# A wavelet-gated 1x1 convolution with layer norm on one core: five up-sampling segments, q made in the y banks, and 1/sigma spread for two tiles at a time

## The chip, the cores and the metric

The kernel runs on one core of a Trainium2 chip. The metric is the device time of one execution in microseconds. The five engines of the core work at once: TensorE (PE in the rows, with its weight loads as PEld), VectorE (DVE), ScalarE (ACT), GpSimd (POOL) and SyncE (SP). SP and POOL here only start DMA transfers. The granted TensorE clock in the rows is a share of 2.4 GHz; its other level is 1.2 GHz.

## The reference, cut to what matters

```
aW, dW = dwt_last(x)                      # db4 filters along the columns, every second sample: 512 -> 259
u_LH = high-pass along the rows of aW     # 259 x 259
u_HL = low-pass along the rows of dW
gm   = sqrt(u_LH**2 + u_HL**2 + 1e-8);   g = 1 / (1 + gm**2 / 0.1**2)
u_k  = x + up(g * u_LH) + up(g * u_HL)    # up: linear resize 259x259 -> 512x512
y    = einsum('bchw,oc->bohw', u_k, conv_w) + conv_b
t    = (y - mean over channels) / sqrt(var over channels + 1e-5) * ln_w + ln_b
out  = relu(t)
```

x is 2 x 64 x 512 x 512 in float32, 128 images of 512 x 512. The two gated detail images are added before the resize, since it is linear, so one image m = g*(u_LH + u_HL) of 259 x 259 goes from the first half of the work to the second.

## The kernel before

**Stage one** goes image by image. PE multiplies an image by the band matrices of the filters, first along the rows ("h", `h_part`, L492, four banks), then, after ACT and DVE have copied h out, along the columns ("w", `w_part`, L503, four banks). Every product is cut into an upper half (contraction rows 0 to 63) and a lower half (rows 64 to 127), which add into the same bank. A step of PE's loop has 32 places n; place n issues the upper part n (places 0 to 15: h of the next image; 16 to 31: w of this one) and the lower part n - LAGS, so that the two halves of the array work side by side. A group of 8 lower parts waits until the same 8 upper parts are done (L532). LAGS is 9. Four lower parts finish a bank: h bank q is done with lower part 4q+3.

Around that stands a ring of waits. DVE's step (`step` in its block) is: copy h bank 0 (L866), gate of an older image (L890), energies (L883), copy h bank 2, the rest of the gate, fold. ACT's step is: copy of w, squares (L741), copy h bank 1 (L723), log (L749, which waits for the energies), copy h bank 3 (L723), exp, copy of w. PE's place 8 of the next image (h bank 2) waits until h banks 2 and 3 are copied, and its place 0 for banks 0 and 1. SP loads image i when h of image i-2 is done, half by half, and stores m of older images.

A part of the last rows of every image (x_last, six transfers, L346) is computed after the 128 images. Before image 1, SP's queue holds all constants (ten transfers), and before image 2 these six.

**Stage two** makes the output in 65 steps of 8 tiles; a tile is a pair of output rows of one batch entry, 128 partitions (2 rows x 64 channels) x 512 columns. Tiles go two at a time, k and k+1. For such a pair PE does

- `conv_m` (L619): the 1x1 convolution of m with the row weights of the resize folded in, for each of 6 column segments and 2 tiles; result q in banks 0 and 1, three segments each. ACT copies bank 0 to q_sb (L810), DVE bank 1 (L986).
- `conv_x` (L639): the convolution of x into the two y banks (four y banks, 2 to 5).
- `up` (L654): the column resize of q, added into the y banks, segment by segment.
- `variances` (L669): for 4 tiles at once, every second pair, the mean over channels of y squared, 512 columns, into one bank (6).
- `spread` (L680): for one tile, 1/sigma of an older tile (LAG = 14 tiles back) spread over the channels, 512 columns, into one bank (7).

In matmul counts, each float32 matmul shows as two instructions in the trace; those of `spread` (float32r) as one.

ACT makes y squared (L816) and the scaled copy of y (L820) of each tile, and once per step the log and exp of the variances (L828, L830). DVE makes the product with 1/sigma (`normalise`, L1032) and the relu (L979) of each tile, once per step the Newton step for 1/sigma (L992 to L1020, 512 columns each) and the row weights (L972). POOL stores the rows (L442).

Each engine takes its instructions in the written order. The trips of PE, ACT and DVE over the tiles are written out by hand: on PE a pair is [variances] - conv_m(k+2) - spread - conv_x(k) - up(k) - spread. DVE's trip begins with the copy of q for tile k+2, then at the third tile of a step (`at == 2`) reads the variances (`read_variance`, L992), then normalises tile k-14, and so on. PE's first `variances` of a step overwrites the bank that `read_variance` reads and waits for it (var_done); in the order before it stands two pairs behind that read.

Of the kernel before, what the change touches and what calls it, by code (L numbers as in the profile page):

```python
# [38 lines left out]
LAGS = 9  # L39
# [5 lines left out]
SEG = [(0, 86), (86, 86), (172, 85), (257, 85), (342, 85), (427, 85)]  # L45
SEGLOW = [0, 42, 86, 129, 172, L - MB]
# [11 lines left out]
VB = 4  # L58
LOW = P // VB // 2
# [79 lines left out]
def selectors():  # L139

    p = np.arange(P)
    mean = np.zeros((P, TPS // VB, P // VB), np.float32)
    spread = np.zeros((P, TPS, P), np.float32)
    for v in range(TPS // VB):
        for at in (0, LOW):
            mean[p, v, at + 2 * v + p // C] = 1.0 / C  # L150
    for t in range(TPS):
        for at in (0, LOW):
            spread[at + P // VB * (t % VB) + 2 * (t // VB) + p // C, t, p] = 1.0
    minus_low = -(p % (P // VB) >= LOW).astype(np.float32)[:, None]
    return mean, spread, minus_low


def build(nc, x, conv_wt, conv_b, ln_w, ln_b, c_bands, c_up, c_rows, c_mean, c_spread, c_low, out):
# [7 lines left out]
    with ExitStack() as ctx:  # L166
# [12 lines left out]
        mean_sel = sb("mean_sel", [P, TPS // VB, P // VB])  # L179
# [24 lines left out]
        q_sb = sb("q_sb", [P, 2, 2, 3, P])  # L204
        y_sq = sb("y_sq", [P, 2 * VB, W])
# [23 lines left out]
        var = sb("var", [P, W])  # L229
        lvar = sb("lvar", [P, W])  # L230
        r_try = sb("r_try", [P, W])
        vr = sb("vr", [P, W])
        vrr = sb("vrr", [P, W])
        rstd = sb("rstd", [P, W])
        r_hi = sb("r_hi", [P, W], F32R)
        r_parts = sb("r_parts", [P, 2, W], F32R)
# [49 lines left out]
        bc_done = sem("bc_done")  # L286
# [17 lines left out]
        def q_bank(h):  # L304
            return banks[:, h, 0:3 * P].rearrange("p (s m) -> p s m", s=3)

        def y_bank(t):
            return banks[:, 2 + t % 4, :]

        v_bank = banks[:, 6, :]  # L310
# [4 lines left out]
        bc_bank = banks[:, 7, :]  # L315
# [3 lines left out]
        def _(sp):  # L319
# [5 lines left out]
            for h in range(2):  # L325
                load_image(0, 0, h)
            sp.dma_start(sums[:].rearrange("p q f s n -> p (q f s n)"), c_bands[:, nb:nb + ns]).then_inc(sums_in, 16)
            for dst, src in ((up_w[:], c_up), (rows_f[:], c_rows),
                             (mean_sel[:], c_mean), (spread_in, c_spread), (minus_low[:], c_low)):
                sp.dma_start(dst, src).then_inc(const_in, 16)  # L330

            sp.dma_start(w_t[:], bass.AP(conv_wt.tensor, 0, [[0, 2], [C, C], [1, C]])).then_inc(const_in, 16)
            for col, src in ((b_col, conv_b), (lnw_col, ln_w), (lnb_col, ln_b)):
                sp.dma_start(col[:], bass.AP(src.tensor, 0, [[0, 2], [1, C], [1, 1]])).then_inc(const_in, 16)
            sp.dma_start(b_rows[:], bass.AP(conv_b.tensor, 0, [[0, P], [1, C]])).then_inc(const_in, 16)

            sp.wait_ge(cleared, 1)
            sp.dma_start(m_dram[:, 0, :], zero_row[:]).then_inc(pads_out, 16)
            sp.dma_start(m_dram[:, MPAD - 1, :], zero_row[:]).then_inc(pads_out, 16)

            for h in range(2):
                load_image(1, 1, h)
            sp.wait_ge(ready, WREADY)
            sp.dma_start(tail_band[:], c_bands[0:TP, nb + ns:]).then_inc(tail_in, 16)
            for r in range(TROWS):
                sp.dma_start(x_last[r * TIMG:(r + 1) * TIMG], x_tail[:, :, H - TROWS + r, :]).then_inc(tail_in, 16)  # L346
# [17 lines left out]
            for i in range(PB, 2 * XB):  # L364
                image(0, i, store=i >= M_LAG)
            with sp.Fori(2, NIMG // XB) as p:
                for k in range(XB):
                    image(p, k)
# [24 lines left out]
            for i in range(NIMG - M_LAG, NIMG):  # L393
                store_m(i, i % 2)
            sp.wait_ge(h_done, NB * (NIMG + NTAIL))
            for t in range(TPS):
                load_x(0, 0, t)
            sp.wait_ge(w_done, 4 * (NIMG + NTAIL))
            for t in range(TPS):
                load_x(1, 1, t)  # L400
            for u in range(2):
# [71 lines left out]
        def _(pe):  # L473
# [133 lines left out]
            def conv_m(p, k):  # L607
# [7 lines left out]
                for h in range(2):  # L615
                    for s in range(3):
                        low = SEGLOW[3 * h + s]
                        for t in range(2):
                            last = nc.tensor.matmul(q_bank(h)[MB * t:MB * t + MB, s, :],  # L619
# [5 lines left out]
            def conv_x_ready(p, k):  # L625
# [4 lines left out]
                if not (isinstance(p, int) and p == 0 and k < 4):  # L630
                    pe.wait_ge(y_copied, 2 * TPS * p + k - 2)
# [11 lines left out]
            def up_ready(p, k):  # L643

                for copied in q_copied:
                    pe.wait_ge(copied, TPS * p + k // 2 + 1)

            def up(k):

                for s, (w0, n) in enumerate(SEG):  # L650
                    for g in range(2):
                        for t in range(2):
                            rows = slice(t * MB, t * MB + MB)
                            last = nc.tensor.matmul(y_bank(k + t)[g * C:(g + 1) * C, w0:w0 + n],  # L654
                                                    q_sb[rows, k // 2 % 2, s // 3, s % 3, g * C:(g + 1) * C],
# [5 lines left out]
            def variances(p, k):  # L661

                u, v = (k % (2 * TPS)) // TPS, k % TPS // VB
# [3 lines left out]
                for t in range(VB):  # L667
                    rows = slice(P // VB * t, P // VB * (t + 1))
                    last = nc.tensor.matmul(v_bank[rows, :], mean_sel[:, v, :], y_sq[:, (k + t) % (2 * VB), :],  # L669
                                            start=(v == 0), stop=(v == TPS // VB - 1))  # L670
                last.then_inc(v_done, 1)

            def spread(p, k, first=False):

                u, t = (k % (2 * TPS)) // TPS, k % TPS
                if t == 0:
                    pe.wait_ge(r_done, 2 * p + k // TPS + 1)
                if not (first and k < 1):
                    pe.wait_ge(norm_done, 2 * TPS * p + k)
                nc.tensor.matmul(bc_bank, spread_sel[:, t, :], r_parts[:, u, :],  # L680
                                 start=True, stop=True).then_inc(bc_done, 1)

            def trip(p, first=False, last=False):
                tiles = TPS if last else 2 * TPS
                for k in range(0, tiles, 2):
                    if k % VB == 2 and not (first and k == 2):
                        variances(p, k - 2 - VB)
                    conv_x_ready(p, k)
                    up_ready(p, k)
                    if not (last and k == tiles - 2):  # L690
                        conv_m(p, k + 2)
                    if not (first and k < LAG):
                        spread(p, k - LAG, first)
                    conv_x(k)
                    up(k)
                    if not (first and k < LAG):
                        spread(p, k + 1 - LAG, first)
# [9 lines left out]
            variances(TRIPS, TPS - VB)  # L707
            for k in range(TPS - LAG, TPS):
                spread(TRIPS, k)
# [3 lines left out]
        def _(act):  # L713
# [92 lines left out]
            def copy_q(p, k):  # L806
# [3 lines left out]
                nc.scalar.copy(q_sb[:, k // 2 % 2, 0], q_bank(0)).then_inc(q_copied[0], 1)  # L810

            def square_y(p, k):
                act.wait_ge(y_done, 2 * TPS * p + k + 1)
                if k % VB == 0 and not (isinstance(p, int) and p == 0 and k < 2 * VB):
                    act.wait_ge(v_done, 2 * TPS // VB * p + k // VB - 1)
                nc.scalar.activation(y_sq[:, k % (2 * VB), :], y_bank(k), ACT.Square, bias=b_cent[:]  # L816
# [6 lines left out]
            def first_rsqrt(n, u, first):  # L823

                act.wait_ge(v_done, TPS // VB * n + TPS // VB)
# [6 lines left out]
            def trip(p, first=False, last=False):  # L832
                tiles = TPS if last else 2 * TPS
                for k in range(tiles):
                    if k % 2 == 0 and not (last and k == tiles - 2):
# [274 lines left out]
```

## Time and profile before

| what | value |
|---|---|
| median of 3 runs | 1982.58 us (1981.89 to 1990.95) |
| the profiled execution's own time | 1983.96 us |
| its span | 1982.3 us |
| mean granted TensorE clock | 0.979 |
| PE busy | 1885.4 us (95%) |
| DVE busy, ACT busy | 1499.3 us (76%), 1421.4 us (72%) |
| DMA moved | 514.42 MB, mean 260 GB/s |

Stage one runs from the start to about 696 us, stage two from there to about 1944 us, and the last 14 tiles and their stores to the end. The page gives shares over the whole span; which wait ends last is a question for each stage by itself, so the rows below are taken stage by stage. PE's matmuls overlap, and their ends are modelled: the time of a group of matmuls is best read from the start of it to the start of what follows.

### The profile page before, as it was taken

The page shows a single profiled execution, that of the slowest core. Times are in us where ns is not written, and L with a number is a line of the kernel's source. Part 1 is how long each engine was busy: PE and PEld are TensorE (multiplying, and loading weights), DVE is VectorE, ACT ScalarE, POOL GpSimd, SP SyncE. Part 2 cuts the span into 40 slices and gives each one's busy share as a digit, 9 for nine tenths or more (in the row PEclk, how much of TensorE's full clock was granted, in tenths as well). Part 3 has the DMA queues.
Part 4 walks back from the last instruction along what each step waited for, and adds up shares of the span by engine and source line. Part 5 has one row for each costly group of instructions (what it writes and reads, how often), then busy time and mean ns, then how long its engine had stood idle before and what let it go on. Part 6 is the DMA issues. An engine that isn't in the chain of part 4 may idle for free.

```text
span 1982.3 us, 134048 instructions
## 1 busy us (share of the span) xinstructions
PE 1885.4 (95%) x55256; PEld 1398.0 (71%) x55256; DVE 1499.3 (76%) x2804; ACT 1421.4 (72%) x2341; POOL 573.0 (29%) x1054
## 2 busy tenths in 40 slices
PE   4899999999999789999999999999999999999994
PEld 4899999999999756666666666666666666666661
DVE  1688888888888637787777777777777777777776
ACT  1788888888888657677676777767767677776772
POOL 0000000000000004444544444444444444445444
PEclk8899999999999989999999999999999999999996
DMA  8688888888888588888888888888889888888864
GB/s 185 200 270 274 276 271 275 276 271 273 276 273 272 142 211 257 281 275 273 277 272 281 272 268 286 269 276 278 277 268 277 278 273 282 273 270 273 281 202 120
DMA packets 285567, 514.42 MB, mean 260 GB/s; under 512 B 36696, under 2 KB 200792, under 8 KB 285528
## 3 DMA queue, kind: packets, MB, share of 16 engines
q1 hardware_dynamic: 235320, 377.36, 63.9%
q0 software_dynamic: 50208, 136.52, 19.9%
q8 instruction: 27, 0.44, 0.1%
q14 instruction: 12, 0.10, 0.0%
HBM read 343.07 MB, written 170.66 MB: 259 GB/s over the span
## 4 chain that ended last, share of the span: by engine, by line
PE 66%; DMA 13%; issue 12%; DVE 4%; POOL 2%; SPq 1%; POOLq 1%; DVEq 0%; ACT 0%
PE banks L492 17%; PE banks L503 14%; DMA out_dram<-z 11%; PE banks L619 11%; PE banks L639 8%; PE banks L654 7%; PE banks L680 6%; PE banks L669 4%; POOL out_dram L442 2%; DVE z L979 1%; DVE z L1032 1%; DMA y<-in_x_dram 1%; DVE vr L999 1%; POOLq L442 1%; DMA m_rows<-m_scratch 1%
## 5 line engine op out<-in xcount | busy, mean ns | idle before, releaser
L442 POOL DMA_DIRECT2D out_dram<-z x1038 | 566.8, 547 | 708.3 <-DVE z L979 445.6
L816 ACT ACTIVATE y_sq<-banks,b_cent 128x512 f32<-128x512 f32 x520 | 357.9, 688 | 250.7 <-PE banks L654 250.7
L503 PE MATMUL banks<-sums,x_rows 64*64 64x70 f32 x16384 | 514.0, 224 | 16.7 <-issue 16.7
L492 PE MATMUL banks<-bands,y 64*64 64x70 f32 x16384 | 489.7, 225 | 30.5 <-issue 21.6
L492 PEld LDWEIGHTS banks<-bands,y 64*64 64x64 f32 x16384 | 460.8, 134 | 48.6 <-issue 38.7
L503 PEld LDWEIGHTS banks<-sums,x_rows 64*64 64x64 f32 x16384 | 467.5, 132 | 22.3 <-issue 17.7
L619 PEld LDWEIGHTS banks<-w_rows,m_rows 128*64 128x64 f32 x6240 | 338.9, 138 | 151.2 <-issue 151.0
L1032 DVE TENSOR_TENSOR z<-banks,y 128x512 f32<-128x512 f32 x520 | 357.4, 687 | 116.3 <-PE banks L680 86.8
L619 PE MATMUL banks<-w_rows,m_rows 128*64 128x128 f32 x6240 | 401.9, 278 | 12.3 <-DVE w_rows L972 7.4
L820 ACT ACTIVATE y<-banks,b_scaled,lnw_col 128x512 f32<-128x512 f32 x520 | 403.2, 775 | 0.0
L654 PEld LDWEIGHTS banks<-up_w,q_sb 64*64 64x64 f32 x12480 | 274.2, 133 | 144.8 <-issue 144.8
L639 PE MATMUL banks<-x_rows,w_cent 64*64 64x512 f32 x2080 | 284.9, 618 | 0.0
L680 PE MATMUL banks<-r_parts,spread_sel 128*128 128x512 f32 x520 | 264.0, 508 | 18.6 <-DVE z L1032 14.9
L654 PE MATMUL banks<-up_w,q_sb 64*64 64x85 f32 (+1 forms) x12480 | 279.4, 234 | 0.0
L979 DVE TENSOR_SCALAR z<-z,lnb_col 128x512 f32<-128x512 f32 x520 | 252.3, 485 | 28.8
L866 DVE COPY x_rows<-banks 128x512 f32<-128x512 f32 x260 | 178.5, 686 | 122.9 <-PE banks L492 117.2
L986 DVE COPY q_sb<-banks 128x384 f32<-128x384 f32 x260 | 144.6, 556 | 158.5 <-PE banks L619 158.5
L810 ACT COPY q_sb<-banks 128x384 f32<-128x384 f32 x260 | 124.7, 480 | 126.2 <-PE banks L619 126.2
L429 POOL DMA_DIRECT2D m_scratch<-m_out x12 | 6.0, 510 | 692.2 <-DVE m_out L904 692.2
L723 ACT COPY x_rows<-banks 128x512 f32<-128x512 f32 x260 | 150.4, 578 | 36.4 <-PE banks L492 31.1
L680 PEld LDWEIGHTS banks<-r_parts,spread_sel 128*128 128x128 f32 x520 | 98.1, 189 | 102.9 <-DVE z L1032 45.1
L732 ACT COPY z<-banks 128x524 f32<-128x524 f32 x260 | 141.5, 595 | 23.7 <-PE banks L503 22.9
(39 smaller groups left out, 1361.1 us busy)
## 6 DMA issues: line engine op xcount, KB each, us to landing
x_rows<-in_x_dram SPq DMA_DIRECT2D x526, 256.0 KB, 5.3
out_dram<-z POOLq DMA_DIRECT2D x1038, 128.0 KB, 5.2
y<-in_x_dram SPq DMA_DIRECT2D x256, 512.0 KB, 4.3
m_rows<-m_scratch SPq DMA_DIRECT2D x260, 259.0 KB, 5.4
m_scratch<-m_out SPq DMA_DIRECT2D x128, 259.0 KB, 4.3
sums<-in_bands_dram SPq DMA_DIRECT2D x1, 536.0 KB, 6.4
x_rows<-in_spread_dram SPq DMA_DIRECT2D x1, 512.0 KB
m_scratch<-m_out POOLq DMA_DIRECT2D x12, 32.4 KB, 7.0
```

What stands on the lines that cost most here:

```text
L442: pool.dma_start(out[b, :, bass.ds(low + g, 1), :].rearrange("c h w -> c (h w)"), z[g * C:(g + 1) * C, u if r >= 0 else 1 - u, t, :]).then ...
L492: last = nc.tensor.matmul(h_bank(q)[HB * c:HB * c + HB, :, HB * k + at:HB * k + at + n], x_in[rows, s, k, P * q + HB * c:P * q + HB * c + HB],
L503: last = nc.tensor.matmul(w_bank(v)[HB * c:HB * c + HB, :, HB * (k // 2) + at:HB * (k // 2) + at + QW], hfilt[rows, s % 2, q, 1 - f, P * b ...
L619: last = nc.tensor.matmul(q_bank(h)[MB * t:MB * t + MB, s, :], m_rows[:, u, b, r + t, low:low + MB], w_rows[:, u, 2 * (r + t):2 * (r + t) ...
L639: nc.tensor.matmul(y_bank(k + t)[g * C:(g + 1) * C, :], w_cent[rows, :], x_rows[rows, u, b, r // 2, g, :], start=True, stop=False, skip_gr ...
L654: last = nc.tensor.matmul(y_bank(k + t)[g * C:(g + 1) * C, w0:w0 + n], q_sb[rows, k // 2 % 2, s // 3, s % 3, g * C:(g + 1) * C], up_w[rows ...
L680: nc.tensor.matmul(bc_bank, spread_sel[:, t, :], r_parts[:, u, :], start=True, stop=True).then_inc(bc_done, 1)
L816: nc.scalar.activation(y_sq[:, k % (2 * VB), :], y_bank(k), ACT.Square, bias=b_cent[:]).then_inc(ysq_done, 1)
L820: nc.scalar.activation(y[:, k // TPS, k % TPS, :], y_bank(k), ACT.Identity, scale=lnw_col[:], bias=b_scaled[:]).then_inc(y_copied, 1)
L866: nc.vector.tensor_copy(hfilt[:, s % 2, q].rearrange("p f n -> p (f n)")[:, 0:n], banks[:, q, 0:n]).then_inc(h_copied[q], 1)
L979: nc.vector.tensor_scalar(zt, zt, lnb_col[:], 0.0, ALU.add, ALU.max).then_inc(relu_done[k % TPS // RG], 16)
L1032: nc.vector.tensor_tensor(z_tile(k), bc_bank, y[:, k2 // TPS, k2 % TPS, :], ALU.mult).then_inc(norm_done, 1)
```

## The change

In stage one LAGS goes from 9 to 12. SP's queue gets another order: images 0 and 1 and the filter sums first, then two constants behind each of images 2 to 6, the padding rows behind image 7, the tail's band behind image 9, and one of the six transfers of x_last behind each of images 10 to 15. DVE's work on the constants moves behind its first 8 image steps. Between the stages SP loads the first x rows ahead of the last three stores of m.

In stage two there are 5 column segments in place of 6. q is written to the y banks of its own pair, three segments in the one and two in the other, so `conv_m` waits until ACT has copied y out of them, and `conv_x` until q is copied out. The order on PE becomes conv_x(k) - up(k) - conv_m(k+2) - spread, first part - variances(k-2) - spread, second part. `variances` takes two tiles, in two parts of 256 columns, on four quarters of one bank, with every pair. `spread` makes two tiles in two parts: each part is two matmuls of 64 contraction rows and 256 columns, one for each tile, in two banks (6 and 7); the second part waits for the first. The bank's other 256 columns are no longer needed, so the Newton step has 256 columns in place of 512. ACT takes both tiles of a pair, then the log and exp, then the copy of q.

```diff
-LAGS = 9
+LAGS = 12
-SEG = [(0, 86), (86, 86), (172, 85), (257, 85), (342, 85), (427, 85)]
+SEG = [(0, 103), (103, 103), (206, 102), (308, 102), (410, 102)]
+QSEGS = [(0, 3), (3, 5)]
+CHUNKS = 2
+CW = W // CHUNKS
         def y_bank(t):
-            return banks[:, 2 + t % 4, :]
+            return banks[:, t % 4, :]
+        def q_bank(k, h):
+            n = QSEGS[h][1] - QSEGS[h][0]
+            return banks[:, (k + h) % 4, 0:n * P].rearrange("p (s m) -> p s m", s=n)
...
                 for h in range(2):
+                    if not (isinstance(p, int) and p == 0 and k < 4):
+                        pe.wait_ge(y_copied, 2 * TPS * p + k - 3 + h)
...
             def variances(p, k):
-                pe.wait_ge(ysq_done, 2 * TPS * p + k + VB)
-                if v == 0 and not (isinstance(p, int) and p == 0 and k < TPS):
+                pe.wait_ge(ysq_done, 2 * TPS * p + k + 2)
+                if k % TPS == 0 and not (isinstance(p, int) and p == 0 and k < TPS):
                     pe.wait_ge(var_done, 2 * p + k // TPS)
...
-                if not (first and k < 1):
-                    pe.wait_ge(norm_done, 2 * TPS * p + k)
-                nc.tensor.matmul(bc_bank, spread_sel[:, t, :], r_parts[:, u, :],
-                                 start=True, stop=True).then_inc(bc_done, 1)
+                if part == 0:
+                    ...
+                    if not (first and k < 2):
+                        pe.wait_ge(norm_done, 2 * TPS * p + k)
+                else:
+                    pe.wait_ge(half_spread, 2 * TPS * p + k + 2)
+                for r in range(2):
+                    rows, tile = slice(HB * r, HB * r + HB), r ^ part
+                    nc.tensor.matmul(bc_bank(tile)[:, CW * r:CW * r + CW], spread_sel[rows, t + tile, :],
+                                     r_parts[rows, u, :], start=True, stop=True, skip_group_check=True
+                                     ).then_inc(bc_done[tile] if part else half_spread, 1)
```

On PE, in the last trip of stage two, this is what stands around a step's first `variances` before (L619 is conv_m, L680 spread, L639 conv_x, L654 up, L669 variances):

```order
L619 MATMUL banks<-w_rows,m_rows 64x128 [waits q_copied0,q_copied1,y_copied,xr_landed01]
L619 MATMUL banks<-w_rows,m_rows 64x128 x11
L680 MATMUL banks<-r_parts,spread_sel 128x512 [waits norm_done]
L639 MATMUL banks<-x_rows,w_cent 64x512 x4
L654 MATMUL banks<-up_w,q_sb 64x86 x8
L654 MATMUL banks<-up_w,q_sb 64x85 x16
L680 MATMUL banks<-r_parts,spread_sel 128x512 [waits norm_done]
L669 MATMUL banks<-y_sq,mean_sel 32x512 [waits var_done,ysq_done]
L669 MATMUL banks<-y_sq,mean_sel 32x512 x3
```

And this is the same place of the changed program (L641 is conv_m, L705 spread, L687 variances, L662 conv_x, L672 up):

```order
L641 MATMUL banks<-w_rows,m_rows 64x128 [waits y_copied,mr_landed01]
L641 MATMUL banks<-w_rows,m_rows 64x128 x5
L641 MATMUL banks<-w_rows,m_rows 64x128 [waits y_copied]
L641 MATMUL banks<-w_rows,m_rows 64x128 x3
L705 MATMUL banks<-r_parts,spread_sel 128x256 [waits norm_done]
L705 MATMUL banks<-r_parts,spread_sel 128x256
L687 MATMUL banks<-y_sq,mean_sel 32x256 [waits var_done,ysq_done]
L687 MATMUL banks<-y_sq,mean_sel 32x256 x3
L705 MATMUL banks<-r_parts,spread_sel 128x256 [waits half_spread]
L705 MATMUL banks<-r_parts,spread_sel 128x256
L662 MATMUL banks<-x_rows,w_cent 64x512 [waits q_copied1,xr_landed01,q_copied0]
L662 MATMUL banks<-x_rows,w_cent 64x512 x3
```

The wait for var_done now stands directly behind the `conv_m` of its own pair, with half a spread between, and `conv_x` behind it waits for the copies of q.

On DVE, in the changed program at the same place, the read of the variances (L1021) stands behind the copy of that pair's q (L1015):

```order
L1015 COPY q_sb<-banks 128x256 [waits y_done,q_done1]
L1021 TENSOR_SCALAR var<-banks 128x256 [waits vr_done,lvar_done]
L1062 TENSOR_TENSOR z<-banks,y 128x512 [waits z_stored010,z_stored110,y_copied,bc_done0]
L1028 TENSOR_TENSOR vr<-var,r_try 128x256 [waits var_done,rtry_done]
L1031 SCALAR_TENSOR_TENSOR vrr<-vr,r_try 128x256 [waits vr_done]
```

This order of DVE is that of before; only the columns are fewer. The first of PE's waits above is thus for an instruction that itself stands behind q_done1 of the same pair.

On SP, the head of the queue before (L322 loads half an image, L346 the tail's rows):

```order
L322 DMA y<-in_x_dram 128x4x256 x2
L327 DMA sums<-in_bands_dram 128x1072
...
L338 DMA m_scratch<-zero_row 128x259
L339 DMA m_scratch<-zero_row 128x259
L322 DMA y<-in_x_dram 128x4x256 x2
L344 DMA tail_band<-in_bands_dram 96x96
L346 DMA x_rows<-in_x_dram 16x8x512 x6
L322 DMA y<-in_x_dram 128x4x256 x11
```

The same of the changed program (L328 loads half an image, L344 a constant):

```order
L328 DMA y<-in_x_dram 128x4x256 x4
L334 DMA sums<-in_bands_dram 128x1072
L328 DMA y<-in_x_dram 128x4x256 x2
L344 DMA up_w<-in_up_dram 128x512
L344 DMA rows_f<-in_rows_dram 128x520
L328 DMA y<-in_x_dram 128x4x256 x2
L344 DMA mean_sel<-in_mean_dram 128x128
```

Image 1 moves ahead of the constants, and image 2 ahead of them too; the tail's rows are moved from before image 2 to behind image 10.

## Rows read from the trace of the kernel before

**Rows 1.** Windows: us; PE, PEld, DVE, ACT, POOL busy (instructions); PEclk; DMA share; GB/s.
```profile
20.00:30.00 10.00, 6.75 (x211) 6.58 (x215) 1.38 (x2) 1.17 (x2) 0.00 (x0) 1.00 1.08 119
...
200.00:400.00 200.00, 196.27 (x10667) 189.00 (x10660) 169.58 (x333) 173.85 (x292) 0.00 (x0) 1.00 0.86 274
...
1200.00:1400.00 200.00, 199.39 (x3609) 125.65 (x3610) 155.54 (x283) 141.18 (x232) 91.28 (x167) 1.00 0.87 276
```

**Rows 2.** Timeline of PE, stage two: start us, us, what, [idle before].
```profile
1203.55 1.53 PE L619 MATMUL banks<-w_rows,m_rows 128*64 128x128 f32 x24
1205.01 0.50 PE L680 MATMUL banks<-r_parts,spread_sel 128*128 128x512 f32 x1
1205.44 1.09 PE L639 MATMUL banks<-x_rows,w_cent 64*64 64x512 f32 x8
1206.35 1.07 PE L654 MATMUL banks<-up_w,q_sb 64*64 64x86 f32 x48
1207.36 0.50 PE L680 MATMUL banks<-r_parts,spread_sel 128*128 128x512 f32 x1
1207.79 1.53 PE L619 MATMUL banks<-w_rows,m_rows 128*64 128x128 f32 x24
1209.41 0.51 PE L680 MATMUL banks<-r_parts,spread_sel 128*128 128x512 f32 x1
...
1212.23 1.06 PE L669 MATMUL banks<-y_sq,mean_sel 128*32 128x512 f32 x8
1213.23 1.53 PE L619 MATMUL banks<-w_rows,m_rows 128*64 128x128 f32 x24
...
1933.79 1.53 PE L619 MATMUL banks<-w_rows,m_rows 128*64 128x128 f32 x24
```

**Rows 3.** Timeline of DVE, stage two: copy of q, read of the variances.
```profile
1205.22 0.56 DVE L986 COPY q_sb<-banks 128x384 f32<-128x384 f32 x1 [0.82 <-PE banks L619]
1205.74 0.69 DVE L992 TENSOR_SCALAR var<-banks 128x512 f32<-128x512 f32 x1
```

**Rows 4.** Groups by line: a DVE operation of 256 columns; busy us, mean ns.
```profile
L902 DVE TENSOR_TENSOR m_out<-scaled,rec 128x256 f32<-128x256 f32 x130 | 55.5, 427 | 12.7
```

**Rows 5.** Timeline of PE, stage one, around places 8 and 17 of a step.
```profile
303.57 0.32 PE L503 MATMUL banks<-sums,x_rows 64*64 64x70 f32 x4
303.86 0.28 PE L492 MATMUL banks<-bands,y 64*64 64x70 f32 x2
...
304.01 1.12 PE L492 MATMUL banks<-bands,y 64*64 64x70 f32 x54
...
305.11 0.22 PE L503 MATMUL banks<-sums,x_rows 64*64 64x70 f32 x2
305.26 0.28 PE L492 MATMUL banks<-bands,y 64*64 64x70 f32 x2
```

**Rows 6.** Timeline of ACT and DVE, stage one, the ring of one image.
```profile
303.04 0.57 ACT L723 COPY x_rows<-banks 128x512 f32<-128x512 f32 x1
...
304.95 0.69 DVE L866 COPY x_rows<-banks 128x512 f32<-128x512 f32 x1 [0.40 <-PE banks L492]
...
306.36 0.71 DVE L883 TENSOR_TENSOR z<-y_sq 128x524 f32<-128x524 f32 x1
...
307.10 0.73 ACT L749 ACTIVATE z<-z,gate_one 128x524 f32<-128x524 f32 x1 [0.52 <-DVE z L883]
307.74 0.57 ACT L723 COPY x_rows<-banks 128x512 f32<-128x512 f32 x1
```

**Rows 7.** Timeline of DVE at the start: first copies of images 0 and 6.
```profile
8.97 0.69 DVE L866 COPY x_rows<-banks 128x512 f32<-128x512 f32 x1 [7.62 <-PE banks L492]
...
73.88 0.69 DVE L866 COPY x_rows<-banks 128x512 f32<-128x512 f32 x1 [0.51 <-PE banks L492]
```

**Rows 8.** Timeline of PE between the stages: the third conv_m.
```profile
709.17 2.83 PE L619 MATMUL banks<-w_rows,m_rows 128*64 128x128 f32 x24 [3.56 <-DMA m_rows<-m_scratch]
```

**Rows 9.** Timeline of PE at the end: one of the last 14 spreads.
```profile
1952.11 0.80 PE L680 MATMUL banks<-r_parts,spread_sel 128*128 128x512 f32 x1 [0.78 <-DVE z L1032]
```

More of the change, by code:

```diff
@@ L397, in _ @@
                 load_x(0, 0, t)
+            for i in range(NIMG - 3, NIMG - 1):
+                store_m(i, i % 2)
             sp.wait_ge(w_done, 4 * (NIMG + NTAIL))
@@ L685, in trip @@
                 for k in range(0, tiles, 2):
-                    if k % VB == 2 and not (first and k == 2):
-                        variances(p, k - 2 - VB)
                     conv_x_ready(p, k)
-                    up_ready(p, k)
+                    conv_x(k)
+                    up(k)
                     if not (last and k == tiles - 2):
@@ L692, in trip @@
                     if not (first and k < LAG):
-                        spread(p, k - LAG, first)
-                    conv_x(k)
-                    up(k)
+                        spread(p, k - LAG, 0, first)
+                    if not (first and k == 0):
+                        variances(p, k - 2)
                     if not (first and k < LAG):
-                        spread(p, k + 1 - LAG, first)
+                        spread(p, k - LAG, 1, first)
             pe.wait_ge(ready, WREADY)
@@ L706, in _ @@
             trip(TRIPS, last=True)
-            variances(TRIPS, TPS - VB)
-            for k in range(TPS - LAG, TPS):
-                spread(TRIPS, k)
+            variances(TRIPS, TPS - 2)
+            for k in range(TPS - LAG, TPS, 2):
+                for part in range(2):
+                    spread(TRIPS, k, part)
         @block.scalar
@@ L833, in trip @@
                 tiles = TPS if last else 2 * TPS
[L834 to L836 removed]
+                for k in range(0, tiles, 2):
+                    for t in (k - 2, k - 1):
+                        if t >= 0:
+                            square_y(p, t)
+                        elif not first:
+                            square_y(p - 1, 2 * TPS + t)
                     if k % TPS == 2 and not (first and k == 2):
                         first_rsqrt(2 * p + k // TPS - 1, 1 - k // TPS, first)
[L839 to L842 removed]
+                    if not (last and k == tiles - 2):
+                        copy_q(p, k + 2)
             act.wait_ge(ready, WREADY)
@@ L931, in _ @@
                 copy_h(0, 0, q)
+            for s in range(2 * XB):
+                step(s // XB, s % XB)
             dve.wait_ge(const_in, 16 * NCONST)
@@ L943, in _ @@
             nc.vector.tensor_tensor(b_scaled[:], b_cent[:], lnw_col[:], ALU.mult).then_inc(ready, 1)
-            for s in range(XB):
-                step(0, s)
-            with dve.Fori(1, last) as p:
+            with dve.Fori(2, last) as p:
                 for s in range(XB):
```

162 lines of the change are left out of this document (85 added, 77 removed).

## The prediction

> **What bounds the kernel now.** I read the windows first, since the page's shares mix two stages. In a window of stage one PE shows 196 of 200 us and DMA a share of 0.86; in one of stage two PE shows 199.4, DVE 155.5, ACT 141.2, DMA 0.87, all at a granted clock of 1.00 [rows 1]. PE is the wall of stage two. The first window's 10667 matmuls, at 256 to an image (32 places of 8), are 41.7 images, or 4.80 us each.
>
> In stage two the timeline of PE gives the step by starts [rows 2]: conv_m 1.46 us (1203.55 to 1205.01), spread 0.43, conv_x 0.91, up 1.01, spread 0.43: 4.24 for a pair. Every second pair adds 1.00 for the variances (1212.23 to 1213.23), and in the other pair conv_m takes 1.62, since the spread behind it waits 0.16. From the third conv_m [rows 8] to the last [rows 2] there are 257 pairs in 1224.62 us: 4.765 each, 19.06 a step, and 65 steps.
>
> PE looks as full in stage one, but a busy PE there partly waits inside its groups. The ring shows it. Place 8 of image A starts at 303.86 [rows 5]; DVE copies h bank 0 from 304.95; squares and energies follow, ACT's log and its copy of h bank 3 end at 308.31 [rows 6]. That copy frees place 8 of the next image. The same hand-over one image earlier took 0.26 (303.04 + 0.57 = 303.61 to 303.86). So 1.09 + 3.36 + 0.26 = 4.71, just under the pace of 4.80. The rest is the wait of lower parts at L532, of which one shows as 0.14 between 305.11 + 0.01 and 305.26 [rows 5].
>
> **The change part by part.** *Conv_m* has 20 instructions in place of 24: 1.46 x 20/24 = 1.22. *Conv_x* stays at 0.91. *Up* has 40 in place of 48, but still 512 columns for each tile: 1.00. *Variances*: half the instructions' columns for two tiles; 0.50 is half of today's 1.00, and I take 0.54 with a little fixed cost (to 0.60). *Spread* is not in the trace in its new form. Two matmuls of 64 rows by 256 columns may run beside each other, as the half-arrays of conv_x and up do; then a part costs half of 0.43, 0.215. If they follow one another, it costs 0.43, or 0.52 if each part also pays a start of its own. I take 0.24, near the first, since conv_x's eight instructions of 512 columns (4096) take 0.91, which only work side by side explains. A pair is then 1.22 + 0.24 + 0.54 + 0.24 + 0.91 + 1.00 = 4.15, a step 16.60, against 4 x 4.765 before.
>
> *The new wait.* The first variances of a step wait for DVE's read, which stands behind the copy of q of the same pair. Count from that conv_m's start: issue ends at 1.22, the last product 0.07 later (1.53 shown against 1.46), DVE starts 0.14 after that (1203.55 + 1.53 to 1205.22) [rows 2, 3]: 1.43. The copy has 256 columns in place of 384; an operation of 256 columns took 0.43 [rows 4], the copy 0.56 and the read 0.69 [rows 3], so both are 0.43 now, with 0.04 of overlap each (0.52 from start to start at 384). The read is done at 2.21, PE goes on at 2.27; half a spread is out at 1.46. PE stands 0.81; with a little for the queue I take 0.85 (0.5 to 1.3), once a step. Behind it stand the variances, the second half spread and conv_x; DVE's next products with 1/sigma wait for that half. Before, the read was two pairs old when the variances came, so this is a cost that was not there. 16.60 + 0.85 + 0.10 for what a step holds beyond my sum = 17.55. That is 1.51 less, x 65 = 98 us; the first seven pairs have no spread, so 95.
>
> *What must stay hidden.* The copies of q now precede conv_x: 0.14 + 0.43 on DVE against 0.24 + 0.54 + 0.24 of PE's work: 0.4 to spare. The wait for the y banks asks of ACT two squares and two copies of y in about 4 us, some 2.6 us of work at its 141 of 200 us. DVE's two products and relus keep their size, and its Newton step and q copies shrink by about 2 us a step. Were the copies of q late by 0.3, it would be 0.3 x 260 = 78 us. DMA moves 276 GB/s x 19.06 = 5.26 MB in a step; in 17.55 it is 300 GB/s, a share of 0.95 by proportion. A step's buffers cover it unless it caps below that.
>
> *Stage one.* LAGS 12 removes the stalls at L532, about 0.1 an image in the way of the ring. But h bank 0 is finished three places later. 54 instructions in the second part of [rows 5] (304.01 to 304.95) are about 0.13 for 8, so three places are 0.38 at most, less when the stall is gone: 4.71 + 0.38 - 0.12 = 4.97. DVE and ACT have the same work, and the ring closes only through that copy. I take 4.96, 0.16 x 124 images = +20 us. Bounds: the ring is slack and PE goes at about 4.5 (-37 us), or nothing of the stall returns, 5.1 (+37).
>
> *The start.* The first copy of image 0 stands at 8.97 and that of image 6 at 73.88 [rows 7]: 73.88 - 6 x 4.80 = 45.1, so 36 us are lost. A good part is the six tail loads, 1.57 MB at 119 GB/s [rows 1], 13 us before image 2. After: one of them (2.2 us) behind each of images 10 to 15 beside 0.86 x 4.8 = 4.1 is 6.3 against 4.96: 8 us late over the six; constants 3; the first steps, with no older image beside them, 4.5: 15.5. Gain 20 (8 to 26). So stage one nets to nothing: +20 - 20.
>
> *Between the stages and the end.* The third conv_m waits 3.56 for rows of m [rows 8]; it now stands behind a conv_x and an up, -4 (0 to -8). The 14 last spreads run at 0.80 + 0.78 = 1.58 a tile [rows 9], 22 us; seven pairs of about 2.75 are 19; six smaller Newton operations (0.69 - 0.43 each) are 1.5: -4.
>
> Sum, against the profiled 1983.96: -95 + 0 - 4 - 4 = 1881. That execution is 1.4 over the median of the runs, 1982.58, so 1880 for a median after.
>
> The trace puts a spread that follows up 1.01 behind up's start, while up follows conv_x after 0.91 [rows 2]; conv_x and up use the array in one shape, spread in another. The Trainium skill says that a change of the tiling mode drains TensorE ("TensorEngine Tiling (Array Packing)", section "Key Properties"). The rows agree, with 0.10 a change. By that rule two pairs, with ten changes of shape in place of nine, would pay one more: 0.10 x 130 = 13 us, and 1893 as an estimate.
>
> **The rivals.**
> *DMA becomes the wall.* For it: 0.86 and 0.87 already, and a gap in a queue does not come back. Against it: the start shows shares over 1.00 [rows 1]. If 0.91 is the most that these small packets give, a step is 19.06 x 0.87 / 0.91 = 18.2 to 18.3, 0.75 x 65 = 50 more: 1928.
> *Stage one obeys PE, not the ring.* For it: PE busy 196 of 200. Against it: 4.71 of 4.80 in the ring. At 4.60 in place of 4.96: -45, 1833.
> *The halves of a spread follow one another.* Part 0.43, step 17.55 + 8 x 0.19 = 19.07 less about 0.2 of the wait that it covers = 18.87: -12 us, -8 for the ends, -1.4: 1962.
> *Slower: the halves follow one another and each pays its own start.* Part 0.52: 17.55 + 8 x 0.28 - 0.25 = 19.54, +31 in stage two, -8 and -1.4: 2005. It decides from a part of about 0.47 on, where a step of 19.18 has eaten the 8 us of the ends. Against it speaks conv_x's 0.91.
>
> **How the numbers follow.** Forecast (stage two 17.55, stage one even) 0.55, its own range 1845 to 1905, from the wait's 0.5 to 1.3 (-23 to +29) and the start's bounds. Stage one by PE 0.14. DMA 0.15. Halves in a row 0.09. The slower one 0.07. A measurement here tells 0.5%, 10 us, from no change; the halves in a row and the DMA case, with misfortune elsewhere, put 0.05 within it, so faster is 0.88, same 0.05, slower 0.07. The range leaves out about 0.06 below (stage one by PE with a short wait) and 0.12 above (the slower case and the worse half of the case before it): 1825 to 1965.
>
> **What would show it.** In the profile after: the variances with a wait for DVE's read of about 0.85, once a step; half a spread to the next group 0.24; starts of the same conv_m 17.55 apart, DMA share near 0.95; no idle time of conv_x before the copies of q; in stage one the copies of h bank 0 4.96 apart, and PE idle at place 8 for ACT's copy of bank 3; image 16's first copy near 8.97 + 15.5 + 16 x 4.96 = 104 us; the last pairs 2.75 apart. I am wrong if a half spread takes 0.43, if conv_x waits in every pair, or if stage one runs under 4.7.

## The result, and the profile after

The changed kernel takes 1956.15 us (median of 4 runs, 1950.15 to 1960.61) against 1983.53 (1981.89 to 1990.95): a ratio of 0.985, 95% interval 0.9827 to 0.9873. It is faster by 27 us, or 1.5%, where 103 us were forecast. The time lies inside the range given (1825 to 1965), and near that of the rival "the halves of a spread follow one another" (1962), but not for that rival's reason, as a run below shows.

The profiled execution has a span of 1958.9 us, 23.4 less than before. Its pieces, from the starts of the same instructions in both traces:

| piece | forecast | measured |
|---|---|---|
| start and stage one, to the copy of h bank 0 of image 127 (655.92 to 682.48) | +20 - 20 | +26.6 |
| from there to the third conv_m (53.2 to 65.5) | -4 | +12.2 |
| third to last conv_m (1224.6 to 1165.6) | -95 | -59.0 |
| last conv_m to the end (48.5 to 45.4) | -4 | -3.1 |

The windows answer to [rows 1]; the columns are us, busy us of PE, PEld, DVE, ACT and POOL, granted clock, DMA share, GB/s.

```profile
200.00:400.00 200.00, 177.13 (x10245) 168.06 (x10240) 162.98 (x321) 171.32 (x280) 0.00 (x0) 1.00 0.82 263
1200.00:1400.00 200.00, 192.99 (x3551) 125.32 (x3540) 142.61 (x299) 141.00 (x244) 98.48 (x178) 1.00 0.94 291
```

Stage one makes 10245 matmuls in 200 us in place of 10667: 5.00 us an image. In stage two PE is no longer full: 7 us of 200 are lost. The timeline of PE over a step, against [rows 2] (L641 conv_m, L705 a part of spread, L687 variances, L662 conv_x, L672 up):

```profile
1200.57 1.31 PE L641 MATMUL banks<-w_rows,m_rows 128*64 128x128 f32 x20
1201.81 0.39 PE L705 MATMUL banks<-r_parts,spread_sel 64*128 64x256 f32 x2
1202.82 0.64 PE L687 MATMUL banks<-y_sq,mean_sel 128*32 128x256 f32 x8 [0.63 <-DVE var L1021]
1203.39 0.39 PE L705 MATMUL banks<-r_parts,spread_sel 64*128 64x256 f32 x2
1203.71 1.09 PE L662 MATMUL banks<-x_rows,w_cent 64*64 64x512 f32 x8
1204.62 1.06 PE L672 MATMUL banks<-up_w,q_sb 64*64 64x103 f32 x40
1205.61 1.31 PE L641 MATMUL banks<-w_rows,m_rows 128*64 128x128 f32 x20
1206.86 0.39 PE L705 MATMUL banks<-r_parts,spread_sel 64*128 64x256 f32 x2
1207.17 0.64 PE L687 MATMUL banks<-y_sq,mean_sel 128*32 128x256 f32 x8
1207.74 0.39 PE L705 MATMUL banks<-r_parts,spread_sel 64*128 64x256 f32 x2
1208.06 1.09 PE L662 MATMUL banks<-x_rows,w_cent 64*64 64x512 f32 x8
...
1221.00 0.64 PE L687 MATMUL banks<-y_sq,mean_sel 128*32 128x256 f32 x8 [0.63 <-DVE var L1021]
```

Read it by starts. A part of spread takes 0.31 to 0.32, not 0.24 (1206.86 to 1207.17). Once a step the same part takes 1.01, because the variances wait for DVE's read: 0.70 of stall, and 18.18 from one such place to the next. DVE's timeline there shows the queue that holds the read, as foretold (L1062 product, L1001 row weights, L1008 relu, L1015 copy of q, L1021 read); it answers to [rows 3]:

```profile
1218.45 0.69 DVE L1062 TENSOR_TENSOR z<-banks,y 128x512 f32<-128x512 f32 x1
1219.06 0.68 DVE L1001 TENSOR_TENSOR w_rows<-rows_f,w_cent 128x512 f32<-128x512 f32 x1
1219.66 0.48 DVE L1008 TENSOR_SCALAR z<-z,lnb_col 128x512 f32<-128x512 f32 x1
1220.19 0.42 DVE L1015 COPY q_sb<-banks 128x256 f32<-128x256 f32 x1
1220.54 0.41 DVE L1021 TENSOR_SCALAR var<-banks 128x256 f32<-128x256 f32 x1
```

What the read needs, ACT's log, started at 1218.25 and took 0.50. The read could have stood before 1219.

Stage one shows the ring: h bank 2's upper part (place 8) now waits for ACT's copy of bank 3, where before it followed at once [rows 5].

```profile
306.74 0.28 PE L512 MATMUL banks<-bands,y 64*64 64x70 f32 x2 [0.72 <-ACT x_rows L749]
```

### The profile page after: what moved, and what is told of

It reads as the page before. It is cut to its first block, busy times and chain, and to the rows that moved or that the text cites. A ratio compares the mean times of both kernels' runs of the same rounds, so it can differ in the third digit from the quotient of the medians.

```text
span 1958.9 us, 131540 instructions
## 1 busy us (share of the span) xinstructions
PE 1763.1 (90%) x53696; PEld 1330.7 (68%) x53696; DVE 1373.8 (70%) x2804; ACT 1391.2 (71%) x2341; POOL 583.6 (30%) x1054
## 4 chain that ended last, share of the span: by engine, by line
PE 35%; DMA 23%; issue 20%; DVE 14%; ACT 3%; POOL 2%; POOLq 1%; DVEq 1%; SPq 0%; ACTq 0%
DMA out_dram<-z 20%; PE banks L512 14%; PE banks L523 6%; PE banks L641 4%; PE banks L662 3%; PE banks L687 3%; DVE z L1062 3%; DVE z L1008 3%; PE banks L672 3%; DVE z L912 2%; DMA y<-in_x_dram 2%; PE banks L705 2%; DVE resid L919 2%; POOL out_dram L462 2%; ACT x_rows L749 2%
## 5 line engine op out<-in xcount | busy, mean ns | idle before, releaser
L512 PE MATMUL banks<-bands,y 64*64 64x70 f32 x16384 | 524.9, 224 | 98.5 <-ACT x_rows L749 44.7
L512 PEld LDWEIGHTS banks<-bands,y 64*64 64x64 f32 x16384 | 490.5, 135 | 124.7 <-issue 118.3
L523 PE MATMUL banks<-sums,x_rows 64*64 64x70 f32 x16384 | 529.5, 224 | 4.3 <-issue 4.3
L1062 DVE TENSOR_TENSOR z<-banks,y 128x512 f32<-128x512 f32 x520 | 357.4, 687 | 244.5 <-ACT y L846 107.3
L523 PEld LDWEIGHTS banks<-sums,x_rows 64*64 64x64 f32 x16384 | 488.1, 135 | 7.0 <-issue 6.9
L672 PEld LDWEIGHTS banks<-up_w,q_sb 64*64 64x64 f32 x10400 | 267.9, 133 | 144.6 <-issue 144.6
L641 PE MATMUL banks<-w_rows,m_rows 128*64 128x128 f32 x5200 | 343.5, 279 | 13.7 <-DVE w_rows L1001 13.7
L641 PEld LDWEIGHTS banks<-w_rows,m_rows 128*64 128x64 f32 x5200 | 280.5, 137 | 47.2 <-issue 14.1
L662 PE MATMUL banks<-x_rows,w_cent 64*64 64x512 f32 x2080 | 284.0, 616 | 2.0 <-DVE q_sb L1015 1.3
L672 PE MATMUL banks<-up_w,q_sb 64*64 64x102 f32 (+1 forms) x10400 | 279.9, 248 | 2.2 <-issue 2.2
L1008 DVE TENSOR_SCALAR z<-z,lnb_col 128x512 f32<-128x512 f32 x520 | 252.2, 485 | 29.6 <-DVE z L1062 1.0
L705 PE MATMUL banks<-r_parts,spread_sel 64*128 64x256 f32 x1040 | 203.1, 386 | 17.2 <-DVE z L1062 15.8
L705 PEld LDWEIGHTS banks<-r_parts,spread_sel 64*128 64x128 f32 x1040 | 98.4, 185 | 168.5 <-issue 168.5
L687 PE MATMUL banks<-y_sq,mean_sel 128*32 128x256 f32 x2080 | 166.1, 391 | 41.5 <-DVE var L1021 41.1
```

The lines of the kernel that those rows point to most:

```text
L512: last = nc.tensor.matmul(h_bank(q)[HB * c:HB * c + HB, :, HB * k + at:HB * k + at + n], x_in[rows, s, k, P * q + HB * c:P * q + HB * c + HB],
L523: last = nc.tensor.matmul(w_bank(v)[HB * c:HB * c + HB, :, HB * (k // 2) + at:HB * (k // 2) + at + QW], hfilt[rows, s % 2, q, 1 - f, P * b ...
L641: last = nc.tensor.matmul(q_bank(k, h)[MB * t:MB * t + MB, s - QSEGS[h][0], :], m_rows[:, u, b, r + t, low:low + MB], w_rows[:, u, 2 * (r ...
L662: nc.tensor.matmul(y_bank(k + t)[g * C:(g + 1) * C, :], w_cent[rows, :], x_rows[rows, u, b, r // 2, g, :], start=True, stop=False, skip_gr ...
L687: last = nc.tensor.matmul(v_bank[at:at + QUAD, :], mean_sel[:, k % TPS // 2, :], y_sq[:, (k + t) % YSQ, CW * chunk:CW * chunk + CW], start ...
L705: nc.tensor.matmul(bc_bank(tile)[:, CW * r:CW * r + CW], spread_sel[rows, t + tile, :], r_parts[rows, u, :], start=True, stop=True, skip_g ...
```

## The experiments

A step of stage two and the pace of stage one are taken from starts in each trace: the reads of the variances 9 to 49, the copies of h bank 0 of images 40 and 120.

**LAGS alone, in both directions.**

```diff
-LAGS = 12
+LAGS = 9
```

> The changed kernel with LAGS back at 9. Theory (a ring through the copy of h bank 0 sets stage one, three places later at LAGS 12): the copies of h bank 0 go from 4.99 us apart to about 4.80, 124 x 0.19 = 24 us less, about 1932. Rival (stage one is 4.99 because of something else in the change): pace and time stay, 1951 to 1961. If the halved clock in the tail's products between the stages comes with LAGS 12, it is gone too and another 8 to 10 us with it, about 1923.

> The kernel before with LAGS 12 and nothing else. Theory (the ring): copies of h bank 0 from 4.80 to about 4.99 apart, 124 x 0.19 = 24 us more, about 2007. Rival (LAGS matters only with the rest of the change): 1982 to 1986. If the clock in the tail's products falls to its lower level here too, another 8 to 10 us, about 2016.

The changed kernel with 9: 1929.63, ratio to before 0.9725 (0.9689 to 0.9762), pace 4.81. The kernel before with 12: 2009.06, ratio 1.0137 (1.0102 to 1.0173), pace 4.99. So LAGS 12 costs 27 us by itself, 24 of them through the pace of stage one (0.19 an image, where 0.16 was forecast), and the ring of the prediction is shown in size. The clock between the stages did not follow LAGS (below).

**The read of the variances earlier on DVE.**

```diff
-                    if stats and at == 2:
-                        read_variance(n, 1 - u, first)
-                    if at == 1 and not last:
+                    if at == 1 and not (first and u == 0):
+                        read_variance(n, 1 - u, first)
+                    if at == 3 and not last:
                         row_weights_of(...)
```

> The changed kernel with DVE's read of the variances moved ahead, to behind the second product of a step (before the copy of q), and the row weights from there to the fourth tile. Theory (PE stands at the first variances of a step only because the read is queued behind the copy of q): the stall of 0.70 us a step goes, step 18.14 to 17.44, 65 x 0.70 = 45 us less, about 1911. Rival one (DMA, at a share of 0.94, is as near a wall): the step stops at about 17.9, 1940. Rival two (the copy of q, now later by the read's 0.43, holds conv_x): the step falls by 0.3 at most, about 1937.

1925.30, ratio 0.9712 (0.968 to 0.9744): 31 us less than the changed kernel. The stall is gone, the step is 17.70, not 17.44: conv_x of another pair now waits 0.28 a step. The copy of q stands there behind the row weights, which I had moved; that these held it is shown only by the last run of this section:

```profile
1207.24 0.69 DVE L1001 TENSOR_TENSOR w_rows<-rows_f,w_cent 128x512 f32<-128x512 f32 x1
1207.84 0.48 DVE L1008 TENSOR_SCALAR z<-z,lnb_col 128x512 f32<-128x512 f32 x1
1208.24 0.42 DVE L1015 COPY q_sb<-banks 128x256 f32<-128x256 f32 x1
```

**The tail loads apart.**

```diff
-            for i in range(PB, 4 * XB):
+            for i in range(PB, 10 * XB):
-                if i == 2 * XB + 1:
+                if i == 3 * XB + 1:
                     sp.wait_ge(ready, WREADY)
-                if i > 2 * XB + 1:
-                    load_tail(i - 2 * XB - 2)
+                if i > 3 * XB + 1 and i % XB == 0:
+                    load_tail(i // XB - 4)
```

> The changed kernel with the tail's band behind image 13 in place of 9 and one of the six tail loads behind images 16, 20, 24, 28, 32 and 36 in place of 10 to 15. Theory (at the start 9 us go to SP's wait for ready behind image 9, and 12 to the six loads, one in each image, where the DMA queue has no slack left): the wait is over before SP comes to it, and a load in every fourth image finds 4 x 0.7 us of slack for its 2.2: 15 to 20 us less, about 1938. Rival one (a load costs its queue time wherever it stands): 9 less, about 1947. Rival two (the start is bound by code and clock, not by DMA): no change, 1951 to 1961.

1943.43, ratio 0.9803 (0.977 to 0.9835): 13 us less, between what the theory and rival one said; rival two is out. In the changed kernel SP's queue stood 8.9 us for `ready` behind image 9 (what it waited for, how long in total, times, longest), and PE waited for images between 60 and 140 us:

```profile
SPq L380 <- DVE b_scaled L974: 8.9, 1, 8.9
```

```profile
PE banks L512 <- DMA y<-in_x_dram: 18.6, 9, 4.8
```

With the loads apart the wait for `ready` is gone and the second line reads:

```profile
PE banks L512 <- DMA y<-in_x_dram: 3.2, 5, 1.2
```

**What a spread costs: each one issued twice.** In the changed kernel each part's two matmuls again, in the kernel before each spread again:

```diff
+                for r in (0, 1):
+                    rows, tile = slice(HB * r, HB * r + HB), r ^ part
+                    nc.tensor.matmul(bc_bank(tile)[:, CW * r:CW * r + CW], spread_sel[rows, t + tile, :],
+                                     r_parts[rows, u, :], start=True, stop=True, skip_group_check=True)
```

```diff
+                nc.tensor.matmul(bc_bank, spread_sel[:, t, :], r_parts[:, u, :],
+                                 start=True, stop=True)
                 nc.tensor.matmul(bc_bank, spread_sel[:, t, :], r_parts[:, u, :],
...
```

> The changed kernel with both matmuls of each spread part issued twice (the second time with the same result). A part takes 0.316 us where 0.24 was taken. Theory A (the two matmuls run beside each other, 0.215, and a fixed 0.10 is paid at each part): the doubled part takes 0.53, the step 18.15 + 7 x 0.215 = 19.65 (one of the eight is hidden by the wait for the read of the variances), about 2054. Theory B (no fixed cost, the two overlap only in part): the doubled part takes 0.63, the step 20.4, about 2100.

> The kernel before with each spread (128 rows, 512 columns) issued twice. Theory one (the 0.43 of before is all columns, and the fixed cost is new with the parts): the doubled spread takes 0.86, the step 19.10 + 8 x 0.43 = 22.5, about 2206. Theory two (a fixed 0.10 was paid before too, at every change of the array's shape): 0.43 + 0.33 = 0.76, the step 21.7, about 2154. By the first the mistake in the forecast was a cost that comes with the split; by the second it was halving a fixed cost, and a split part should then have taken 0.27.

One run each: 2003.38, step 18.91, and 2100.72, step 20.80. Both are far below what either theory said. Timeline of PE, changed kernel with doubled parts (L705 the added pair, L709 the second):

```profile
1203.04 0.39 PE L705 MATMUL banks<-r_parts,spread_sel 64*128 64x256 f32 x2
1203.27 0.28 PE L709 MATMUL banks<-r_parts,spread_sel 64*128 64x256 f32 x2
1203.48 0.64 PE L687 MATMUL banks<-y_sq,mean_sel 128*32 128x256 f32 x8
```

and the kernel before with doubled spreads (L680, L682):

```profile
1202.54 0.51 PE L680 MATMUL banks<-r_parts,spread_sel 128*128 128x512 f32 x1
1202.88 0.40 PE L682 MATMUL banks<-r_parts,spread_sel 128*128 128x512 f32 x1
1203.21 1.53 PE L619 MATMUL banks<-w_rows,m_rows 128*64 128x128 f32 x24
```

The doubled part takes 1203.48 - 1203.04 = 0.44 in place of 0.32, so a pair of matmuls adds 0.12. The doubled spread takes 0.67 in place of 0.43, so 512 columns add 0.24. The two halves do run beside each other, at half of 0.24. What is left is the same in both: 0.43 - 0.24 = 0.19 and 0.32 - 0.12 = 0.20. A visit of PE to spread, between groups of other shapes, has a fixed cost of 0.20 us, before as after. The split does not add to it, and halves only the 0.24.

**The stores of m first, between the stages.**

```diff
-            for i in range(NIMG - M_LAG, NIMG - 3):
+            for i in range(NIMG - M_LAG, NIMG):
                 store_m(i, i % 2)
...
-            for i in range(NIMG - 3, NIMG - 1):
-                store_m(i, i % 2)
-            store_m(NIMG - 1, (NIMG - 1) % 2)
```

> The changed kernel with the last three stores of m back ahead of the first x rows on SP's queue. Theory (DVE's products for images 126 and 127 wait 3.36 and 0.59 us for the stores of older images that stand behind eight loads of x rows): from the copy of h bank 0 of image 127 to the third conv_m about 4 us less than 65.5, 61.5; the time 4 us less, inside the spread of single runs. Rival (the loads of x rows then come late and conv_x waits for them): 65 or more.

1954.68 in one run, the stretch 63.4: 2 us less, not 4. DVE's waits in the changed kernel (first fence) are gone, but the third conv_m waits again, 2.35 for rows of m (second fence, of this run), as in [rows 8].

```profile
723.01 0.43 DVE L931 TENSOR_TENSOR m_out<-scaled,rec 128x256 f32<-128x256 f32 x1 [3.36 <-DMA m_scratch<-m_out]
...
734.86 0.43 DVE L931 TENSOR_TENSOR m_out<-scaled,rec 128x256 f32<-128x256 f32 x1 [0.59 <-DMA m_scratch<-m_out]
```

```profile
738.82 1.98 PE L638 MATMUL banks<-w_rows,m_rows 128*64 128x128 f32 x20 [2.35 <-DMA m_rows<-m_scratch]
```

**All four, and two places for the row weights.** LAGS 9, the early read (the relu of the step's second tile behind the copy of q), the tail loads apart, the stores first:

> The changed kernel with four edits: LAGS 9, DVE's read of the variances ahead of the copy of q (with the relu of the step's second tile behind that copy, so that the copy is not later), the tail loads apart behind images 16 to 36, the stores of m first. If the parts add up: LAGS 24, read 31 in the run alone and 18 more if the copy of q no longer holds conv_x, loads 13, stores 4: 1956 - 72 = 1884 to 1956 - 90 = 1866. Rival (DMA, at a share of 0.97 in the run with the early read, is the wall at a step of 17.70): no more than 1956 - 72 = 1884.

1886.78, ratio 0.9513 (0.9463 to 0.9563), 69 us under the changed kernel: near the sum of the parts, 72, and the step stays at 17.70. That is what the rival DMA forecast, so it is not ruled out yet. The relu was not what held the copy. Then the row weights later, at LAGS 9 and 10:

```diff
-                    if at == 3 and not last:
+                    if at == 5 and not last:
                         row_weights_of(...)
```

> The kernel of the four edits with DVE's row weights at a step's sixth tile in place of the fourth. In the trace of the four edits conv_x of one pair a step waits 0.28 us; DVE's copy of q there (1206.47) stands behind the row weights (1205.47). Theory (that queue is what remains): the wait goes, step 17.70 to 17.42, 65 x 0.28 = 18 us less, 1887 to 1869. Rival (DMA at a share of 0.97 is the wall): step 17.70 and 1887 stay, and the wait moves to rows of x, of m or to the stores.

> The same with LAGS 10 in place of 9. Theory one (the ring grows by 0.125 us a place, and from 9 to 12 the step grew by 0.19 in place of 0.375 because the stalls of the lower parts, about 0.19, fell away; with one place more than at 9 they are already gone): pace 4.99 - 2 x 0.125 = 4.74, 8 us less than at LAGS 9. Theory two (each place brings a third of the 0.19): pace 4.87, 8 us more.

1948.94 and 1944.30: 62 and 58 us slower than the four edits, step 18.67. The wait of conv_x went, but the next step's conv_m needs these weights right after the pair's up, and now waits for them. I had the place a pair too late:

```profile
1215.46 1.06 PE L669 MATMUL banks<-up_w,q_sb 64*64 64x103 f32 x40
1217.69 1.31 PE L638 MATMUL banks<-w_rows,m_rows 128*64 128x128 f32 x20 [1.16 <-DVE w_rows L998]
```

The LAGS part of it came out: pace 4.73 at LAGS 10 against 4.81 at 9 and 4.99 at 12. The stalls of the lower parts end with the tenth place, and each of the two places after it costs the ring 0.13. Last, the row weights directly behind the copy of q:

```diff
+                    if at == 4 and not last:
+                        row_weights_of(p + u, 1 - u, first and u == 0)
```

> The four edits with LAGS 10 and DVE's row weights directly behind the copy of q at a step's fifth tile. At the sixth tile they ended at 1217.55, behind PE's conv_m of the next step, which could have begun at 1216.46 and waited 1.2 us; DVE has 0.6 us without work behind that copy of q (1214.27 to 1214.88), so there they end near 1214.7 and hold neither conv_m nor the copy. Theory (DVE's queue was all): step 17.70 to 17.42, stage one at 4.73, so 1887 - 18 - 8 = 1861. Rival (at a share of 0.97 DMA sets the step): 17.70 stays, 1879.

1859.74, ratio 0.9357 (0.9315 to 0.9399), step 17.44, pace 4.73: the fastest here, 96 us under the changed kernel. That it meets the 1861 is in part luck. Of the 28 us between its trace and that of the four edits, 15 are in stage two and 7 ahead of image 127's copy, where 18 and 8 were expected; 7 lie between the stages, where this run had the higher clock (below). In stage two PE is full again, while DMA moves 300 GB/s:

```profile
1200.00:1400.00 200.00, 199.81 (x3678) 130.19 (x3678) 149.26 (x314) 145.82 (x252) 99.55 (x179) 1.00 0.97 300
```

## Why the prediction was right in sign and wrong in size

In the profiled pair the gain is 23 us in place of 103. Of the 80 us that are missing, 36 are in stage two, 27 at the start and in stage one, 16 between the stages and 1 at the end.

**Stage two, -59 for -95.** The mechanism held; one term was mis-sized. By the medians of the starts between 1000 and 1600 us: conv_m 1.24 (1.22), each part of spread 0.316 (0.24), variances 0.57 (0.54), conv_x 0.91 and up 1.00 as taken, the stall 0.71 a step (0.85), the rest 0.04 (0.10). The step is 18.15 where 17.55 was forecast, and the parts of spread alone are 8 x 0.076 = 0.61 of that, 40 us. I halved all of the 0.43, although a fixed 0.20 of it does not go with columns.

The Trainium skill puts a drain at each change of the tiling mode ("TensorEngine Tiling (Array Packing)", section "Key Properties"). The runs agree in kind: a second matmul in the same shape adds 0.24 us, and a visit costs about 0.20 on top. I weighed the one visit more of two pairs (13 us, in an estimate beside the sum) and not the eight of a step whose price I had halved.

Other groups show the same in the change itself. Variances with half the columns take 0.57 for 1.00, and conv_m with 20 instructions 1.24 for 1.46, so by an estimate from these rows 0.14 and 0.15 us of them do not scale either. Which part of the 0.20 is the change of shape and which the waits ahead of it was not separated.

**The new wait** was in the place foretold and of nearly the size. The early read shows that it was only an order on DVE. Of the three signs of being wrong that the prediction names, none came: no half spread took 0.43, conv_x did not wait in every pair, and stage one kept above 4.7.

**Stage one's pace** is right: 4.99 for 4.96, +24 us, by the ring; both LAGS runs confirm it. The rival "stage one obeys PE" is out; its time should read 1835, since 1880 less 45 is that and not 1833.

**The start, no gain for -20.** This step failed, in what the moved loads cost. Loss at the start is the copy of image 40 less 40 times the pace, less the first copy: 36.6 before and 38.0 in the changed kernel. Two other traces with the start of before have 32.9 and 30.6, four others with the changed start 30.5 to 32.6. Cut at images 6 and 16 in the same way, in us:

| start | to image 6 | images 6 to 16 | images 16 to 40 |
|---|---|---|---|
| before; two other traces | 36.1; 30.6, 32.8 | 0.5; -0.1, 0.1 | 0.0 |
| forecast | 7.5 | 8 | 0 |
| changed; four other traces | 17.4; 13.5 to 17.5 | 20.6; 14.9 to 17.2 | 0.0 |
| loads apart, five traces | 15.6 to 18.8 | 1.4 to 2.3 | 6.0 to 10.2 |

So the new order did win at the start, 19 of the 29 us forecast up to image 6. It gave them back between images 6 and 16, where 20.6 us were lost for a forecast of 8. What stands there is SP's wait for `ready` (8.9 us), which I had put at nothing, and the six tail loads, which I had put at 8. With both moved, 1.4 to 2.3 us are lost there, so these two are the cause; no run moved only one, so their shares are not separated. The loads have a price behind images 16 to 36 too: 6 to 10 us.

That the images were late before, as the prediction had it, needs a second look at the profile. These are PE's waits in the first 90 us of the kernel before:

```profile
PE banks L503 <- issue: 13.6, 4, 8.5
PE banks L492 <- issue: 11.3, 6, 8.2
PE banks L492 <- DMA y<-in_x_dram: 8.8, 4, 5.1
```

"Issue" only means that the profile names nothing that ended the wait. The two longest ended with an image all the same. Here are the two places on PE, and SP's issue of images 1 and 2:

```profile
20.03 2.13 PE L492 MATMUL banks<-bands,y 64*64 64x70 f32 x32 [8.20 <-issue]
38.84 0.49 PE L503 MATMUL banks<-sums,x_rows 64*64 64x70 f32 x3 [8.54 <-issue]
```

```profile
13.53 1.06 SPq L322 DMA_DIRECT2D y<-in_x_dram  x2
19.97 34.98 SPq L322 DMA_DIRECT2D y<-in_x_dram  x8
```

The first half of image 1 landed 6.4 us after its issue at 13.53, and that of image 2, behind the six tail loads, 18.7 us after its issue at 19.97: 0.1 and 0.2 us before PE went on. In the kernel before with LAGS 12 the profile itself puts the second wait down to the image (6.39 us, to 37.82). So of the 28.6 us of waits after the first copy some 20 ended with an image. In the changed kernel 11.4 us of "issue" are left in the first 90 us; what ends those stays open.

**Between the stages, +12 for -4.** The wait of the third conv_m (3.56 us) went, as said. Two things came. DVE's last gates wait 3.36 and 0.59 for stores behind the x rows. And the tail's products ran at a granted clock of 0.50, where before they ran at 1.00. That is not the change's: the kernel before with doubled spreads has the same program up to there and shows 0.50 too, and a stretch of 61.7 in place of 53.2. Windows of the tail's products, the kernel before, then that run:

```profile
663.00:671.00 8.00, 6.76 (x119) 6.46 (x110) 3.29 (x7) 3.64 (x7) 0.00 (x0) 1.00 0.11 35
```

```profile
661.00:669.00 8.00, 7.96 (x118) 7.62 (x116) 2.73 (x6) 3.27 (x5) 0.00 (x0) 0.50 0.11 35
```

PE had stood for 1.60 and 1.24 us just ahead of them in the first, for 2.97 at once in the second, and for 2.85 in the changed kernel. All twelve traces other than that of the kernel before show one such stop, of 2.02 to 3.81 us, and a clock of 0.50 behind it. In eleven of them it stayed at 0.50 for 24 to 27 us. In the fastest kernel, after a stop of 2.71, the clock was back at 1.00 after 7 us, and the stretch was 54.5. Why PE stops once or twice, and why the clock came back early there, stays open.

So some 8 of the 12 us come and go with the run, and the trace of the kernel before was the unusual one. At the lower clock the stretch is 61.6 and 61.7 in the two other traces with this code of before, 65.1 to 67.6 in five with the changed code, and 61.1 to 63.4 in four with the stores first. The change's own part is thus about +4, where -4 was forecast.

It arises ahead of the first conv_m, which waits for DVE's work behind those gates. The first conv_m comes 48.7 and 49.1 us after the copy of h bank 0 of image 127 with the code of before, 53.9 to 56.1 with the changed code, and 48.7 to 50.5 with the stores first. The step that failed here is that the prediction put the moved stores at nothing.

**DMA as the wall** is out at these steps: at a share of 0.97 and a step of 17.44 PE has no wait left between 1000 and 1600 us.

## What to carry to other kernels

Before a duration is scaled with the work in it, find its fixed part: issuing the same instruction twice shows both in one trace, and here nearly half of a 0.43 us matmul was fixed. When the profile names nothing that ended a wait, set its end beside the landings: two waits of 8 us under "issue" ended 0.1 and 0.2 us after an image had landed. Loads moved out of the way of one image stand in the way of others, and a wait in the issuing queue needs a price too: here 15 to 21 us where 8 were taken. A wait added between two queues is worth a look at what stands ahead of its releaser: here moving one 0.41 us read and one 0.68 us product on an engine that was 71% busy took 0.71 us off a step, 46 us in all.

## What the hardware showed that was not expected

A matmul of 128 rows and 512 columns of float32r adds 0.24 us behind one of its own shape, and 0.43 between others. Two of 64 rows and 256 columns add 0.12 together. The same program up to the tail's products ran them at a granted clock of 1.00 in one trace and of 0.50 in another, with 8 us between.
